# Attention in a transformer layer on one core: the values product of two heads in one pass, odd slots only

**Profile.** The page is one execution under the profiler, slowest core; times in us unless marked ns, Lnnn a source line. Parts: engine busy times, 40 slices in busy tenths (PEclk is TensorE's granted clock), DMA queues, the critical chain, the costliest instruction groups (busy, mean ns, idle before and its releaser), DMA issues.

```text
span 1040.4 us, 15274 instructions
## 1 busy us (share of the span) xinstructions
PE 1027.5 (99%) x4966; PEld 870.4 (84%) x4966; DVE 792.1 (76%) x2153; ACT 510.2 (49%) x1170; POOL 477.9 (46%) x370
## 2 busy tenths in 40 slices
PE   8999999999999999999999999999999999999997
PEld 7878888888888888888888888888888878888885
DVE  6676767788888888888888999876466696478776
ACT  6465555556556556555545455552422441342443
POOL 5254224334343433433524645441379675667632
PEclk9999999999999999999999999999999999999999
DMA  7887776767665666666565455511021012011013
GB/s 263 252 293 231 210 222 204 213 199 222 205 192 169 189 187 192 200 195 182 161 195 162 145 172 156 164 44 41 1 82 41 1 40 72 11 40 42 11 41 121
DMA packets 95806, 149.89 MB, mean 144 GB/s; under 512 B 9200, under 2 KB 60400, under 8 KB 95728
## 3 DMA queue, kind: packets, MB, share of 16 engines
q1 hardware_dynamic: 88816, 136.35, 43.1%
q10 hardware_dynamic: 6912, 12.59, 4.0%
HBM read 94.37 MB, written 54.53 MB: 143 GB/s over the span
## 4 chain that ended last, share of the span: by engine, by line
PE 91%; DVE 3%; DMA 2%; POOL 2%; issue 1%; SPq 0%; ACT 0%; POOLq 0%; DVEq 0%; ACTq 0%
PE ps L1592 67%; PE ps L1626 11%; PE ps L1810 10%; PE ps L1729 1%; DMA v_aside<-stage 1%; PE ps L1648 1%; POOL raw L698 1%; POOL work L806 1%; DVE work L1450 1%; DMA probs<-in_w_v 1%; DMA fraw<-in_w_gate 0%; POOL work L800 0%; DVE mid_lo L1149 0%; PE ps L1731 0%; DVE raw L1474 0%
## 5 line engine op out<-in xcount | busy, mean ns | idle before, releaser
L674 POOL TENSOR_TENSOR pt_lo<-pt_lo,pt_hi 128x512 fp32r<-128x512 f32 (+1 forms) x128 | 200.1, 1586 | 274.7 <-ACT pt_hi L936 273.3
L1042 ACT ACTIVATE probs<-probs,negmax 128x128 f32<-128x128 f32 (+3 forms) x256 | 141.9, 557 | 175.5 <-DVE negmax L1325 175.5
L1592 PE MATMUL ps<-xt_hi,wa_lo 128*128 128x512 f32 x352 | 137.7, 391 | 0.0
L1298 DVE STREAM_TRANSPOSE turned<-probs 128x256 f32<-128x256 f32 (+1 forms) x384 | 133.7, 379 | 5.2 <-DMA aside<-turned 3.0
L1592 PE MATMUL ps<-xt_lo,wa_hi 128*128 128x512 f32 x352 | 137.6, 391 | 0.0
L1592 PE MATMUL ps<-xt_hi,wa_hi 128*128 128x512 f32 x352 | 137.3, 390 | 0.0
L1320 DVE CUSTOM_DVE_ANT_0 probs<-ps,mask 128x256 f32<-128x256 f32 (+2 forms) x192 | 103.3, 552 | 2.1 <-issue 0.5
L698 POOL TENSOR_SCALAR raw<-fraw,nthr 128x512 f32<-128x512 f32 x48 | 85.6, 1787 | 34.8 <-issue 14.2
L1592 PE MATMUL ps<-wd_hi,mid_hi 128*128 128x512 f32 x256 | 100.7, 393 | 0.0
L1592 PE MATMUL ps<-wd_hi,mid_lo 128*128 128x512 f32 x256 | 99.7, 389 | 0.0
L1592 PE MATMUL ps<-wd_lo,mid_hi 128*128 128x512 f32 x256 | 99.6, 389 | 0.0
(11 more groups left out here) (236 smaller groups left out, 2361.7 us busy)
## 6 DMA issues: line engine op xcount, KB each, us to landing
aside<-turned SPq DMA_DIRECT2D x64, 640.0 KB, 3.0
pt_lo<-aside SPq DMA_DIRECT2D x256, 160.0 KB, 3.2
v_aside<-stage SPq DMA_DIRECT2D x16, 512.0 KB, 5.0
vals<-v_aside SPq DMA_DIRECT2D x64, 128.0 KB, 3.8
resid<-in_x_t SPq DMA_DIRECT2D x16, 256.0 KB, 5.4
raw<-in_w_q SPq DMA_DIRECT2D x16, 256.0 KB, 4.1
fraw<-in_w_up ACTq DMA_DIRECT2D x16, 256.0 KB, 3.8
raw<-in_w_dense SPq DMA_DIRECT2D x16, 256.0 KB, 4.7
```

Of the source, the lines that this page charges most:

```text
L674: nc.gpsimd.tensor_tensor(to, to.bitcast(F32), in_quarters(pt_hi[:, :], lo, hi).bitcast(F32), ALU.subtract).then_inc(pt_split, 1)
L1042: nc.scalar.activation(t, t, ACT.Exp, bias=negmax[:, n % 2, i:i + 1], scale=SCALE, accum_out=rowsum[:, n % 2, i:i + 1]).then_inc(exp_done, 1)
L1298: last = nc.vector.transpose(to, probs[:, at:at + P * len(js)].rearrange("p (j kb k) -> p j kb k", kb=4, k=32))
L1592: last = mm(bank_ap, w, v, start=n == 0, stop=n == len(terms) - 1)
```

**Old kernel.**

| | before |
|---|---|
| median of 3 runs | 1043.83 us (1042.42 to 1044.36) |
| profiled execution: time, span | 1042.3 us, 1040.4 us |
| busy: TensorE, its weight load | 99%, 84% |
| busy: VectorE, ScalarE, GpSimd | 76%, 49%, 46% |
| granted TensorE clock | 0.998 |
| chain that ended last, TensorE's share | 91%, 11% of it in the line of `pv` |
| longest wait of TensorE in `pv` | 0.5 us, once, for the values |

**Computes.**

```python
# x: (4, 512, 512); w_q: (512, 16*128); w_kv: (512, 2*4*128); w_dense: (16*128, 512)
scores = jnp.einsum('bqgpd,bkgd->bgqpk', q, k) * 128 ** -0.5
scores = jnp.where(causal[None, None, :, None, :], scores, -jnp.inf)
probs = jax.nn.softmax(scores, axis=-1)
ctx = jnp.einsum('bgqpk,bkgd->bqgpd', probs, v).reshape(b, sq, 16 * 128)
attn = jnp.einsum('bse,eh->bsh', ctx, w_dense)
x = layernorm(x + attn)
x = layernorm(x + ffn(x))   # silu(x @ tern(W_up).T) * (x @ tern(W_gate).T) @ tern(W_down).T
```

**Patch.**

`pv` takes two heads: each matmul has the columns of both heads as its moving operand. The result lies in two PSUM banks (6 and 7), each holding two query tiles of both heads, with one matmul for each values tile and bank that the mask leaves. It runs in odd slots only, for the heads three and two slots back. `pt_hi` now has two buffers and is filled for both heads in even slots, `pt_lo` likewise; SyncE reads both heads back in the odd slot. `vals` goes from two buffers to one, filled after the last product that reads it. The context is read out of PSUM in four pieces a pair. With bank 7 taken, the key projection has no bank of its own and takes a turn bank, and the turns are spread anew over the slots.

```diff
-        with nc.sbuf_tensor("t_4", [P, 2, 2, S], F32) as t_4:
-            pass
-        vals = sb("vals", [P, 2, 2, S], F32R)
+        vals = sb("vals", [P, 2, S], F32R)
         stage = sb("stage", [P, 2, 2, S], F32R)
         probs = sb("probs", [P, PW])
-        pt_hi = sb("pt_hi", [P, PW], F32R)
+        with nc.sbuf_tensor("before_t_4", [P, PW], F32), nc.sbuf_tensor("t_4", [P, 2, S], F32) as t_4:
+            pass
+        pt_hi = sb("pt_hi", [P, 2, PW], F32R)
...
         K_BANK, Q_BANK, CTX_BANK = 3, 5, 6
-        TURN_BANKS = (7, 4)
-        UP_BANKS, GATE_BANKS, DOWN_BANKS, X1_BANKS = (3, 0), (5, 2), (6, 1, 7, 4), (7, 4)
-        TOT = ps[:, K_BANK, 0:3]
+        TURN_BANKS = (4, 3)
+        UP_BANKS, GATE_BANKS, DOWN_BANKS, X1_BANKS = (0, 1), (5, 2), (6, 7, 3, 4), (3, 4)
+
+        TOT = flat[:, S_PSUM[2] + 3 * P:S_PSUM[2] + 3 * P + 3]
...
-        for b, t, s, at in ((0, 1, 0, behind), (0, 2, 0, behind), (0, 3, 0, behind), (1, 0, 2, amid), (1, 1, 2, behind),
-                            (1, 2, 3, amid), (1, 3, 3, behind), (2, 0, 4, amid), (2, 1, 4, behind), (2, 2, 5, amid),
-                            (2, 3, 6, behind), (3, 0, 8, behind), (3, 1, 9, amid), (3, 2, 10, behind),
-                            (3, 3, 12, behind)):
+        for b, t, s, at in ((0, 1, 0, behind), (0, 2, 0, behind), (0, 3, 0, behind), (1, 0, 1, amid), (1, 1, 1, behind),
+                            (1, 2, 2, amid), (1, 3, 3, amid), (2, 0, 4, amid), (2, 1, 4, behind), (2, 2, 5, behind),
+                            (2, 3, 8, behind), (3, 0, 9, amid), (3, 1, 9, behind), (3, 2, 12, behind),
+                            (3, 3, 13, amid)):
             at[s].append(("v", b, t))
+
+        for g, b in [(g, b) for g in range(G) for b in range(B)][1:]:
+            behind[(g * B + b) * HPG - 2].append(("k", g, b))
         for k in range(G * B - 1):
             s = k * HPG + HPG + 2
             amid[s].append(("out", k, 0))
             amid[s + 1].append(("out", k, 1))
             behind[s + 1].append(("out", k, 2))
-            (amid[s + 2] if k < G * B - 2 else behind[s + 1]).append(("out", k, 3))
+            (amid[s + 2].insert(0, ("out", k, 3)) if k < G * B - 2 else behind[s + 1].append(("out", k, 3)))
...
-        def by_query(ap):
-
-            return ap.rearrange("p (a i r) -> p i a r", a=4, i=QT)
-
-        def in_fours(ap):
-            return ap.rearrange("p (i a r) -> p i a r", a=4, i=QT)
+        def ctx_of(half, par):
+
+            return ps[:, CTX_BANK + half, par * 2 * P:(par + 1) * 2 * P].rearrange("p (a i r) -> p i a r", a=4, i=2)
+
+        def in_fours(ap, half):
+            return ap[:, half * 2 * P:(half + 1) * 2 * P].rearrange("p (i a r) -> p i a r", a=4, i=2)
...
-                if k >= 2:
-                    sp.wait_ge(ctx_ready, START + (k - 1) * HPG)
-                sp.dma_start(vals[:, k % 2, :, t * P:(t + 1) * P].bitcast(F32),
-                             v_aside[b][:, :, t, g * P:(g + 1) * P]).then_inc(v_landed[k % 2], 16)
-
-            def turn(head, pairs, par):
+                sp.wait_ge(ctx_ready, START + k * HPG)
+                sp.dma_start(vals[:, :, t * P:(t + 1) * P].bitcast(F32),
+                             v_aside[b][:, :, t, g * P:(g + 1) * P]).then_inc(v_landed, 16)
+
+            def send(head, pairs, par):
 
                 sp.wait_ge(turn_landed[par], 16 * TURNS * (pairs + 1))
                 sp.sem_inc(sp_passed, 1)
                 sp.wait_ge(turn_done, head + 1)
                 sp.dma_start(aside[par], turned[:]).then_inc(turn_sent[par], 16)
-                for p in soon[head]:
-                    keep_v(p)
-                sp.wait_ge(ctx_ready, START + head - 1)
+
+            def read_back(head, pairs, par):
+
+                sp.wait_ge(ctx_ready, START + head // 2 * 2)
                 sp.sem_inc(sp_passed, 1)
                 sp.wait_ge(turn_sent[par], 16 * (pairs + 1))
...
-            early_fetches = {1: ((0, 0), (0, 1), (0, 2), (0, 3)), 3 * HPG + 1: ((3, 3),)}
-            fetches = {4: ((1, 0), (1, 1)), 5: ((1, 2), (1, 3)), 7: ((2, 0), (2, 1)), 8: ((2, 2), (2, 3)),
-                       11: ((3, 0), (3, 1)), 12: ((3, 2),)}
-            fetches |= {k * HPG - 3 + t: ((k, t),) for k in range(B, G * B) for t in range(QT)}
+            fetches = {k * HPG + 1 + t // 2: ((k, t // 2 * 2), (k, t // 2 * 2 + 1)) for k in range(G * B) for t in (0, 2)}
...
-                    turn(head, head // 2, n % 2)
+                    if n % 2:
+                        read_back(head - 1, head // 2, 0)
+                    send(head, head // 2, n % 2)
+                    for p in soon[head]:
+                        keep_v(p)
+                    if n % 2:
+                        read_back(head, head // 2, 1)
...
+                    if n % 2 == 0 and g * N + n:
+                        pt_low(g * N + n - 2, 0)
+                        pt_low(g * N + n - 1, 1)
...
-                    if n:
-                        pt_low(g * N + n - 1, (n - 1) % 2)
-                    else:
-                        if g > 0:
-                            pt_low(g * N - 1, 1)
...
+                if kind == "k":
+                    act.wait_ge(turn_ready, turn_of[p] + 1)
+                    act.wait_ge(scores_ready, (b * B + t) * HPG * 3)
+                    copy(kt[:, 0, :], turn_bank(p)).then_inc(k_hi, 1)
...
-            def ctx_evacuate(head, b, h):
-                act.wait_ge(ctx_ready, START + head + 1)
-                copy(in_fours(mid_of(b, h)[0]), by_query(ps[:, CTX_BANK, :])).then_inc(ctx_hi, 1)
+            def ctx_evacuate(pair, b, h):
+
+                act.wait_ge(ctx_ready, START + 2 * pair + 2)
+                for half in (0, 1):
+                    for par in (0, 1):
+                        copy(in_fours(mid_of(b, h + par)[0], half), ctx_of(half, par)).then_inc(ctx_hi, 1)
...
-                    if n >= 2 or g > 0:
-                        ctx_evacuate(g * N + n - 2, done_b, done_h)
-                    if n or g > 0:
-                        pt_high((g * N + n - 1) // 2, (n - 1) % 2)
+                    if n % 2 and g * N + n > 1:
+                        ctx_evacuate((g * N + n - 3) // 2, done_b, done_h - 1)
+                    if n % 2 == 0 and g * N + n:
+                        pt_high((g * N + n) // 2 - 1, 0)
+                        pt_high((g * N + n) // 2 - 1, 1)
...
-            def ctx_low(head, b, h):
-                dve.wait_ge(ctx_hi, START + head + 1)
-                hi, lo = mid_of(b, h)
-                low(in_fours(lo), by_query(ps[:, CTX_BANK, :]), in_fours(hi)).then_inc(ctx_split, 1)
+            def ctx_low(pair, b, h):
+                for half in (0, 1):
+                    dve.wait_ge(ctx_hi, START + 4 * pair + 2 * half + 2)
+                    for par in (0, 1):
+                        hi, lo = mid_of(b, h + par)
+                        last = low(in_fours(lo, half), ctx_of(half, par), in_fours(hi, half))
+                        if half:
+                            last.then_inc(ctx_split, 1)
...
-            def pv(head, par):
-
-                k = head // HPG
-                pe.wait_ge(v_landed[k % 2], 16 * QT * (k // 2 + 1))
-                pe.wait_ge(ctx_split, START + head)
-                n = 0
-                for pt, done, halves in ((pt_hi[:, :], pt_hi_done, (0, 1)), (pt_lo[:, par, :], pt_split, (0,))):
+                project(ps[:, Q_BANK, :], wa_hi[:, h, :], wa_lo[:, h, :], b).then_inc(q_ready, 1)
+
+            def pv(pair):
+
+                pe.wait_ge(v_landed, 16 * QT * (2 * pair // HPG + 1))
+                pe.wait_ge(ctx_split, START + 2 * pair)
+                for part, (pt, done, halves) in enumerate(((pt_hi, pt_hi_done, (0, 1)), (pt_lo, pt_split, (0,)))):
+                    moving = pt[:, :, :].rearrange("p h (a c) -> p h a c", a=4)
                     for j in range(QT):
                         if j < 2:
-                            pe.wait_ge(done, START + head * 2 + j + 1)
-                        moving = in_quarters(pt, 32 * PAIRS[j], 32 * (PAIRS[j] + QT - j))
+                            pe.wait_ge(done, START + pair * 4 + 2 + j + 1)
                         for half in halves:
-                            last = mm(in_quarters(ps[:, CTX_BANK, :], 32 * j, P),
-                                      vals[:, k % 2, half, j * P:(j + 1) * P], moving, start=n == 0, stop=n == 3 * QT - 1)
-                            n += 1
-                last.then_inc(ctx_ready, 1)
+                            for bank in (0, 1)[j // 2:]:
+                                i = max(j, 2 * bank)
+                                width = 32 * (2 * bank + 2 - i)
+                                of = 32 * (PAIRS[j] + i - j)
+                                to = ps[:, CTX_BANK + bank, :].rearrange("p (h a c) -> p h a c", h=2, a=4)
+                                last = mm(to[:, :, :, 2 * 32 - width:], vals[:, half, j * P:(j + 1) * P],
+                                          moving[:, :, :, of:of + width], start=part + half + j == 0,
```

(149 more changed lines are left out.)

**Outcome.** The edit cost 0.73% of the run time.

| | before | changed |
|---|---|---|
| median | 1043.12 us (1042.03 to 1044.36, 4 runs) | 1050.18 us (1049.91 to 1052.24, 4 runs) |
| ratio, 95% interval | | 1.0073 (1.0057 to 1.0089) |
| profiled execution: time, span | 1042.3, 1040.4 us | 1049.9, 1048.1 us |

The account below looks back on a forecast made before the run. The prediction took TensorE to bound the kernel in the loop over heads: 1043.8 us, less 8.5 us from wider matmuls, plus 1 us for stalls, gives 1036.3 us, range 1031.5 to 1043.

Parts of the forecast that it names:

- a gain of 8.5 us from wider matmuls: Values product: 0.2 to 0.35 us saved a pair over 32 pairs, 6.5 to 11 us, taken as 8.5.
- 1 us of stalls: Given back from the gain for TensorE stalls, mostly in the last group.
- TensorE bounds the kernel, and fewer matmuls save time: Loop over heads: TensorE busy 9.12 of 9.12 us; 18 matmuls instead of 24 a pair, 3.54 us instead of 3.70.
- slow restarts of 0.06 us: After the values products, a 512-column matmul takes 0.29 instead of 0.23 us; one of two such delays a pair goes.
- 0.137 us for a matmul of 256 columns: Values product of a pair: time for each of six such matmuls; by column count alone 0.113 us.
- VectorE is busy for 7.24 us in a slot that shrinks to 7.3 us: Slots without the product: one shrinks to about 7.3 us, the next to about 8.1; VectorE alone is busy 7.24 us.
- its lag is absorbed by the longer slots that follow: Head loop: VectorE's delay in short slots is made up in the following slots of about 10 and 13.5 us.
- Stalls mostly in the last group, with its extra VectorE work: Last group: most of the 1 us given back falls there, because VectorE has extra work.
- The strongest other side: Single value buffer: 15 refills, with VectorE's lag, hold TensorE 0.8 us each, 12 us, ending at 1047; chance of slower 0.13.

**Why the prediction was wrong.**

The forecast was a gain of 8.5 us from wider matmuls less 1 us of stalls, 1036.3 us; measured were 1050.18 us, 0.73% slower.

- *TensorE bounds the kernel, and fewer matmuls save time.* Right for the saving. The product of a pair takes 3.48 us where two singles took 3.70, and both slow restarts of 0.06 us behind them are gone: 0.34 us a pair. Where nothing disturbs them, four slots take 38.77 us instead of 39.47. With the old matmuls put back into the new schedule the kernel took 1060.8 us, so the wider ones are worth about 10 us. The forecast of 8.5 was a little low: it let only one restart go, and its 0.137 us for a matmul of 256 columns held the slow start after one of 128.
- *VectorE is busy for 7.24 us in a slot that shrinks to 7.3 us, and its lag is absorbed by the longer slots that follow; 1 us for stalls.* This is the step that failed. The new schedule cost 18 us (ratio 1.0172 with the old matmuls in it), not 1. The lengths of the short slots were forecast well: undisturbed they take 7.26 and 8.02 us. But the forecast took VectorE's time as fixed. GpSimd now makes the low parts of two heads in one run of 6.2 us instead of two runs of 3.1 us in separate slots, and the run reaches into the divisions of the slot that follows a short one. A division of 128 columns then took 1.98 us and ended with GpSimd's instruction, and the next, of 256 columns, 1.39 us; with GpSimd idle the two take 0.53 us together. Over the kernel the divisions rose from 92.2 to 123.9 us, VectorE delivered the low part of the queries late, and TensorE waited for it nine times, 7.3 us in all.
- **Main cause of the outcome.** GpSimd's longer runs hold up VectorE, and VectorE holds up TensorE. With GpSimd's subtraction cut to 4 columns of each quarter (the rest of the low part left out) the changed kernel took 1040.9 us (ratio 0.9983), and the kernel before, cut in the same way, also 1040.9 us (0.9984). The subtraction thus costs the changed kernel 7.7 us more than it costs the one before (2.4 us either way), as much as the measured loss. It is the largest cause found, but it is less than half of the 18 us. That the division and GpSimd's instruction exclude each other is read from their ends in the trace (331.33 beside 331.25 us, 332.64 beside 332.50). The Trainium skill, SBUF — State Buffer, section "SBUF: two separate sides", says that VectorE in a mode with two ports and GpSimd take a shared pair of ports as an exclusive lock for a whole instruction. The trace agrees in that the held-up divisions ended with the instruction of GpSimd that ran beside them; in which mode VectorE ran no trace shows.
- *Stalls mostly in the last group, with its extra VectorE work.* In part. From slot 60 to the end the changed kernel lost 7.5 us, but mostly where the attention passes into the feed-forward part, of which the sum had nothing. A load of weights stood in SyncE's queue behind the read-back of the last head and went out at 679.8 instead of 674.7 us; TensorE waited 2.7 us, and the next seven or eight matmuls ran at half the clock, which cost 1.5 us. With that load moved ahead the kernel took 1048.9 us, 1.3 us less, which is within the noise of four runs, so this load does not explain most of the loss. The trace also has a wait of 2 us for VectorE at an output tile, and waits for the values. With GpSimd's subtraction cut the kernel still lost about 6 us here.
- *The strongest other side: the one value buffer, refilled late 15 times, 0.8 us each, 1047 us.* The direction was right and the mechanism was not the one. TensorE waited for the values twice, 1.5 us in all. It comes to 3.6 us when GpSimd's subtraction is cut and TensorE runs earlier.

What stays open is the other half of the 18 us. With most of GpSimd's subtraction left out and both kinds of loads (the last gate weights and the residual tiles) moved in the queue, the kernel is 2.7 us faster than the one before with the same cut, not 10. Where the time goes can be read from the trace with the cut alone: slots 15 to 22 take 81.5 us, where undisturbed slots of the same kind take 77.5, and about 6 us are lost from slot 60 on. These 4 and 6 us and the 7.7 us of GpSimd come to 17.7 us, an estimate across kernels. Which part of the schedule would give the 10 us back was not found, and a GpSimd run that is spread out with all of the computation kept was not tried.

**What to carry to other kernels.**

A schedule that pairs two heads for one engine pairs them for all of them. Before counting on slack, put the runs of every engine side by side in the new slots, and look for instructions of another engine that are slowed by what they run beside: here a division stretched from 0.27 to 2 us while its engine looked busy and not waiting. Then follow each in-order queue across the new order, since a load behind a later read-back is as late as the read-back. And when two schedules are compared slot by slot, compare them where both have done the same work, or work put off looks like time gained.

**What the runs showed of the hardware.**

The slowing does not depend on the size of VectorE's instruction. In the kernel before, the negation of four maxima, which takes 0.17 us where GpSimd is idle, took 1.20 us and ended at 311.35, with GpSimd's run (308.22 + 3.10 = 311.32):

```profile
310.15 1.20 DVE L1325 TENSOR_SCALAR negmax<-rowmax 128x4 f32<-128x4 f32 x1
```

```profile
308.22 3.10 POOL L674 TENSOR_TENSOR pt_lo<-pt_lo,pt_hi 128x512 fp32r<-128x512 f32 x2 [1.43 <-ACT pt_hi L936]
```

The profile counts this as busy time, not as waiting. It did not meet every instruction. Those that read PSUM were not stretched: in the changed kernel the first pass over the masked scores of 256 columns took 0.41 us inside GpSimd's run (at 326.17 us) and outside it (at 317.68). Nor were two kinds that stay in SBUF: none of the 256 reciprocals took over 0.17 us, and none of the 384 transposes over 0.45.

The clock did not answer alike to like waits. A wait of 2.0 us before an output tile in slot 63 was followed by full clock in the changed kernel, and by 0.54 in the kernel with both kinds of loads moved:

```profile
664.15 0.50 PE L1589 MATMUL ps<-wd_hi,mid_hi 128*128 128x512 f32 x1 [2.02 <-DVE resid_late L1181]
```

```profile
665.34 0.75 PE L1590 MATMUL ps<-wd_hi,mid_hi 128*128 128x512 f32 x1 [2.01 <-DVE resid_late L1182]
665.20:668.00 2.80, 2.66 (x6) 2.10 (x7) 2.77 (x11) 1.33 (x3) 2.80 (x3) 0.54 0.87 292
```

There, as behind the wait of 2.7 us in the changed kernel, some eight matmuls took 0.43 us each instead of 0.23, which cost 1.5 to 1.7 us. So in these two traces a wait of TensorE of 2 to 3 us cost more than half as much again.
